# Weight quantization moved into the head loop and the column loop of a fused attention and FFN kernel

## The edit

The three quantization loops at the end of a block become helpers, and the helpers are called inside the loops of the block: at the start of each head one chunk of the down weights and one of the gate weights, and at the start of each `oc` two chunks of the up weights. The number of chunks, their sizes, the tiles and the instructions of a chunk stay.

```diff
+            def emit_wq_chunk(kind, c):
+                sl = c % 2
+                if kind == "d":
+                    b.dma("sp", f"p2wd{sl}", lambda e, c=c, sl=sl: e.dma_start(
+                        out=wdst[sl][:], in_=wdT[c * 128:(c + 1) * 128, :]),
+                        writes=[f"p2_wd{sl}"])
+                else:
...
+                b.op("dve", lambda e, sl=sl, kind=kind: e.tensor_scalar(
+                    qa2[:], wdst[sl][:], taucol[kind][:], None, ALU.is_gt),
+                    reads=[f"p2_wd{sl}", f"taucol_{kind}"], writes=["p2_qa"])
+                b.op("dve", lambda e, sl=sl, kind=kind: e.tensor_scalar(
+                    qb2q[:], wdst[sl][:], ntaucol[kind][:], None, ALU.is_lt),
+                    reads=[f"p2_wd{sl}", f"ntaucol_{kind}"], writes=["p2_qb"])
+                b.op("dve", lambda e, sl=sl: e.tensor_tensor(
+                    wqd_sb[sl][:], qa2[:], qb2q[:], ALU.subtract),
+                    reads=["p2_qa", "p2_qb"], writes=[f"p2_wqd{sl}"])
+                if kind == "d":
+                    b.dma("act", f"p2wdo{sl}", lambda e, c=c, sl=sl: e.dma_start(
+                        out=wqd_h[c * 128:(c + 1) * 128, :], in_=wqd_sb[sl][:]),
+                        reads=[f"p2_wqd{sl}"])
...
             for hh in range(H):
+                emit_wq_chunk("d", blk * 16 + hh)
+                emit_wq_chunk("g", blk * 16 + hh)
                 pp = hh % 2
...
-            for k in range(16):
-                wc = blk * 16 + k
-                sl = wc % 2
-                b.dma("sp", f"p2wd{sl}", lambda e, wc=wc, sl=sl: e.dma_start(
...
-            for k in range(16):
-                c = blk * 16 + k
-                rt, cq = c % 16, c // 16
-                sl = c % 2
...
+            def emit_wu_chunk(c):
+                rt, cq = c % 16, c // 16
+                sl = c % 2
+                b.dma("sp", f"p3wu{sl}", lambda e, rt=rt, cq=cq, sl=sl: e.dma_start(
...
+                b.dma("act", f"p3wuo{sl}", lambda e, rt=rt, cq=cq, sl=sl: e.dma_start(
+                    out=wqu_h[:, rt:rt + 1, cq * 1024:(cq + 1) * 1024],
+                    in_=wqu3[sl][:]),
+                    reads=[f"p3_wqu{sl}"])
+
             for oc in range(16):
+                emit_wu_chunk(blk * 32 + 2 * oc)
+                emit_wu_chunk(blk * 32 + 2 * oc + 1)
                 pp = oc % 2
                 b.dma("act", f"p3x{pp}", lambda e, oc=oc, blk=blk, pp=pp: e.dma_start(
                     out=xT_t[pp][:],
...
-            for k in range(32):
-                c = blk * 32 + k
-                rt, cq = c % 16, c // 16
-                sl = c % 2
-                b.dma("sp", f"p3wu{sl}", lambda e, rt=rt, cq=cq, sl=sl: e.dma_start(
...
```

More of the change, by code:

```diff
@@ L567, in build_program @@
                     writes=[("p2_q",)])
+            def emit_wq_chunk(kind, c):
[6 more added lines that the diff above has]
+                    rt, cq = c % 16, c // 16
+                    b.dma("sp", f"p2wd{sl}", lambda e, rt=rt, cq=cq, sl=sl: e.dma_start(
+                        out=wdst[sl][:], in_=wgT[rt * 128:(rt + 1) * 128,
+                                                 cq * 2048:(cq + 1) * 2048]),
+                        writes=[f"p2_wd{sl}"])
+                b.op("dve", lambda e, sl=sl, kind=kind: e.tensor_scalar(
[11 more added lines that the diff above has]
+                        reads=[f"p2_wqd{sl}"])
+                else:
+                    rt, cq = c % 16, c // 16
+                    b.dma("act", f"p2wdo{sl}", lambda e, rt=rt, cq=cq, sl=sl: e.dma_start(
+                        out=wqg_h[:, rt:rt + 1, cq * 2048:(cq + 1) * 2048],
+                        in_=wqd_sb[sl][:]),
+                        reads=[f"p2_wqd{sl}"])
             for hh in range(H):
+                emit_wq_chunk("d", blk * 16 + hh)
+                emit_wq_chunk("g", blk * 16 + hh)
                 pp = hh % 2
@@ L748, in build_program @@
                     writes=[("p3_ofm",)])
+            def emit_wu_chunk(c):
+                rt, cq = c % 16, c // 16
+                sl = c % 2
+                b.dma("sp", f"p3wu{sl}", lambda e, rt=rt, cq=cq, sl=sl: e.dma_start(
+                    out=wust3[sl][:], in_=wuT[rt * 128:(rt + 1) * 128,
+                                              cq * 1024:(cq + 1) * 1024]),
+                    writes=[f"p3_wu{sl}"])
+                b.op("dve", lambda e, sl=sl: e.tensor_scalar(
+                    qa3[:], wust3[sl][:], taucol["u"][:], None, ALU.is_gt),
+                    reads=[f"p3_wu{sl}", "taucol_u"], writes=["p3_qa3"])
+                b.op("dve", lambda e, sl=sl: e.tensor_scalar(
+                    qb3[:], wust3[sl][:], ntaucol["u"][:], None, ALU.is_lt),
+                    reads=[f"p3_wu{sl}", "ntaucol_u"], writes=["p3_qb3"])
+                b.op("dve", lambda e, sl=sl: e.tensor_tensor(
+                    wqu3[sl][:], qa3[:], qb3[:], ALU.subtract),
+                    reads=["p3_qa3", "p3_qb3"], writes=[f"p3_wqu{sl}"])
+                b.dma("act", f"p3wuo{sl}", lambda e, rt=rt, cq=cq, sl=sl: e.dma_start(
+                    out=wqu_h[:, rt:rt + 1, cq * 1024:(cq + 1) * 1024],
+                    in_=wqu3[sl][:]),
+                    reads=[f"p3_wqu{sl}"])
             for oc in range(16):
+                emit_wu_chunk(blk * 32 + 2 * oc)
+                emit_wu_chunk(blk * 32 + 2 * oc + 1)
                 pp = oc % 2
```

## The program it belongs to

```python
# layer: windowed attention with rotary positions, layer norm, then a ternary-weight FFN
x = _layernorm(x + attn(x, Wq, Wk, Wv, Wo))           # 16 heads of 128, window 512
x = _layernorm(x + ffn(x, w_gate, w_up, w_down))      # 2048 -> 8192 -> 2048

def _quant_weight(w):
    scale = jnp.mean(jnp.abs(w)) + EPS
    return jnp.clip(jnp.round(w / scale), -1.0, 1.0), scale
def _quant_act(x):
    s = jnp.max(jnp.abs(x), axis=-1, keepdims=True) / 127.0 + EPS
    return jnp.clip(jnp.round(x / s), -128.0, 127.0), s
def _qlinear(x, w):
    wq, ws = _quant_weight(w); xq, xs = _quant_act(x)
    return jnp.einsum('bsi,oi->bso', xq, wq) * xs * ws
ffn = lambda x: _qlinear(silu(_qlinear(x, w_gate)) * _qlinear(x, w_up), w_down)
```

## Where the time went without the edit

| | before |
|---|---|
| time, median of 2 runs (lowest, highest) | 11532.09 us (11466.28, 11597.89) |
| the profiled execution: time | 11481.1 us |
| its span, slowest core | 11479.4 us |
| busy in the span: PE | 5264.2 us (46%) |
| busy: DVE | 4284.0 us (37%) |
| busy: ACT | 966.4 us (8%) |
| chain that ended last: DMA, PE, DVE, ACT | 37%, 29%, 21%, 6% |
| granted TensorE clock, mean of core 4 | 0.683 |

### Its profile

One profiled execution on the slowest core, in us unless ns is written; L12 is line 12 of the kernel. 1 busy time (PEld: TensorE's weight loads), 2 busy tenths in 40 slices (PEclk: granted clock), 3 DMA queues, 4 the chain that ended last, 5 costly groups with the idle time before them and its releaser, 6 DMA issues.

```text
span 11479.4 us, 63269 instructions; the slowest of 8 cores (11427.4 to 11479.4 us)
## 1 busy us (share of the span) xinstructions
PE 5264.2 (46%) x19252; PEld 1940.2 (17%) x19252; DVE 4284.0 (37%) x5733; ACT 966.4 (8%) x1616; POOL 15.5 (0%) x73
## 2 busy tenths in 40 slices
PE   4555554232332312320269999962434333425731
PEld 1222220000000000110024444420111111102310
DVE  5666322424233335335434444432333333320012
ACT  0000001011111100100100000000000000000002
POOL 0000000000000000000000000000000000000000
PEclk9888775555555555665679999975556555657865
DMA  7755640413223163233232222212121222122222
GB/s 222 203 167 165 194 140 23 144 60 114 91 82 122 47 198 100 63 110 119 85 116 78 81 74 76 76 60 66 46 54 45 54 42 54 46 68 86 84 81 75
DMA packets 571939, 1093.41 MB, mean 95 GB/s; under 512 B 50506, under 2 KB 318923, under 8 KB 552911
## 3 DMA queue, kind: packets, MB, share of 16 engines
q1 hardware_dynamic: 465620, 917.35, 28.1%
q10 hardware_dynamic: 105984, 172.01, 4.2%
HBM read 791.34 MB, written 297.82 MB: 95 GB/s over the span
## 4 chain that ended last, share of the span: by engine, by line
DMA 37%; PE 29%; DVE 21%; ACT 6%; issue 5%; SPq 1%; DVEq 1%; ACTq 0%; POOL 0%; POOLq 0%
DMA p_hl<-h_h 8%; PE p_g L975 8%; PE p_u L986 8%; PE p_dn L1166 4%; DMA p_wqd<-wqd_h 3%; DMA p_wt<-wdT 3%; DMA p_wu<-wuT 3%; DMA p_wt<-wgT 3%; DMA p_wt<-wuT 2%; ACT p_pt L597 2%; PE p_pr L757 2%; DMA p_wd<-wgT 2%; DVE p_redc L298 2%; PE p_sm L619 2%; DVE p_rec L630 2%
## 5 line engine op out<-in xcount | busy, mean ns | idle before, releaser
L1166 PE MATMUL p_dn<-p_hqr,p_wqd 128*128 128x512 bf16 x2048 | 905.1, 621 | 1518.4 <-DVE p_hqr L1147 1518.4
L975 PE MATMUL p_g<-p_xq,p_wqg 128*128 128x512 bf16 x4096 | 907.6, 380 | 7.4 <-POOL p_probe L961 7.4
L986 PE MATMUL p_u<-p_xq,p_wqu 128*128 128x512 bf16 x4096 | 904.9, 379 | 0.0
L417 PE MATMUL p_qps<-p_xfm,p_whalf 128*128 128x512 bf16 x2304 | 589.1, 408 | 243.5 <-DVE p_whalf L401 166.7
L757 PE MATMUL p_pr<-p_ofm,p_wo 128*128 128x512 bf16 x1024 | 275.0, 430 | 925.3 <-DMA p_ofm<-ofm_h 925.3
L1135 DVE TENSOR_TENSOR p_qt<-p_hl,p_s2ib 128x512 f32<-128x512 f32 x256 | 177.2, 692 | 1265.9 <-DMA p_hl<-h_h 1265.9
L1166 PEld LDWEIGHTS p_dn<-p_hqr,p_wqd 128*128 128x128 bf16 x2048 | 262.8, 137 | 2163.5 <-issue 2163.5
L298 DVE TENSOR_REDUCE p_redc<-p_wt 128x1 f32<-128x1024 f32 x384 | 467.6, 1218 | 409.3 <-DMA p_wt<-wdT 227.1
L1166 PE MATMUL p_dn<-p_hqm,p_wqd 128*128 128x512 bf16 x2048 | 451.6, 384 | 322.7 <-DMA p_hqm<-hq_h 322.7
L592 PE MATMUL p_sc<-p_q,p_k 128*128 128x128 bf16 (+3 forms) x512 | 242.5, 474 | 696.4 <-DMA p_q<-qrot_h 672.3
L619 PE MATMUL p_sm<-p_pt,c_ones_bf 128*1 128x128 bf16 (+3 forms) x512 | 217.6, 425 | 640.5 <-DVE p_pt L600 531.5
(11 more groups left out here) (195 smaller groups left out, 5118.1 us busy)
## 6 DMA issues: line engine op xcount, KB each, us to landing
p_wt<-wgT SPq DMA_DIRECT2D x128, 512.0 KB, 4.2
p_wt<-wuT SPq DMA_DIRECT2D x128, 512.0 KB, 4.4
p_wt<-wdT SPq DMA_DIRECT2D x128, 512.0 KB, 4.7
p_wd<-wdT SPq DMA_DIRECT2D x64, 1024.0 KB, 7.7
p_wd<-wgT SPq DMA_DIRECT2D x64, 1024.0 KB, 7.7
p_wu<-wuT SPq DMA_DIRECT2D x128, 512.0 KB, 5.0
h_h<-p_h SPq DMA_DIRECT2D x128, 512.0 KB, 3.9
p_hl<-h_h SPq DMA_DIRECT2D x256, 256.0 KB, 3.7
```

Source lines behind the costliest of these rows:

```text
L417: e.matmul(q_ps[pp][:], whalf[:, ic * 1024 + ol * 128: ic * 1024 + (ol + 1) * 128], xfm[:, ic * T + tb: ic * T + tb + WIN], start=(ic == 0 ...
L975: b.op("pe", lambda e, ic=ic, sl=sl, t0=t0, half=half, q2=q2: e.matmul(g_ps[half][:, q2 * 512:(q2 + 1) * 512], wqg[sl][:, ic * 256 + woff: ...
L986: b.op("pe", lambda e, ic=ic, sl=sl, t0=t0, half=half, q2=q2: e.matmul(u_ps[half][:, q2 * 512:(q2 + 1) * 512], wqu[sl][:, ic * 256 + woff: ...
L1166: b.op("pe", lambda e, ic=ic, hq_ap=hq_ap, ohc=ohc: e.matmul(dn_ps[ohc][:], wqd_sl[:, ic * 1024 + ohc * 128: ic * 1024 + (ohc + 1) * 128], ...
```

## Forecast, written ahead of the run

VectorE and the chunk loads were taken to set the pace in the quantization stretches. Terms of 160 - 542 + 230, about -150 us, from the median 11532 gave a forecast of 11400 us, range 11230 to 11560.

## On the chip

Faster: a run takes 0.73% less time than it did.

| | before | with the change |
|---|---|---|
| time, median (lowest, highest) | 11539.75 us of 40 runs (11466.23, 11780.61) | 11455.16 us of 41 runs (11390.77, 11643.45) |
| ratio to before | 1 | 0.9927, 95% interval 0.9908 to 0.9947 |
| span of the profiled execution, slowest core | 11479.4 us | 11440.7 us |
| busy: PE, DVE, ACT | 5264.2, 4284.0, 966.4 us | 5330.8, 4272.8, 965.9 us |
| chain that ended last: DMA, PE, DVE, ACT | 37%, 29%, 21%, 6% | 36%, 27%, 23%, 5% |

The ratio is worth 0.0073 x 11540 = 84 us, and its interval 61 to 106 us. Busy times hardly move; the times of the two stages that were edited do, in opposite directions. The table gives the mean of the eight cores in the two profiled executions.

What follows compares the result with a forecast made beforehand.

Steps and rivals of the forecast that it cites:

- the sum: Whole kernel: 160 us added in stage 2, 542 us removed and 230 us added in stage 3, about -150 us.
- Stage 2 loses its double buffer: Stage 2, each head: d and g chunks share a slot, so the g load starts only after d's two compares, 2.5 us.
- The price of that, 2.5 us a head and 160 us: Stage 2: a pair takes about 12.6 us instead of 10.1, 2.5 us more, times 64 heads, plus 160 us.
- In a head the pair hides nothing: Stage 2, each head: VectorE's queue is serial and ScalarE's exponentials follow both chunk stores, so the pair lies between two heads.
- The strongest other way: Stage 2: competing g loads land at the 11.4 us maximum, 5.4 us more on 64 heads, 345 us; 11,750 us in all.
- Stage 3 loses the stretches and the waits behind them, 542 us: Stage 3: four blocks lose the 110 us stretch, three also the 34 us wait for the next block, 542 us.
- The column grows from 6.9 to 10.5 us: Stage 3 column loop: two chunks 4.2 us, issue 0.8, x landing 4.8, add 0.7; times 64, plus 230 us.
- the forecast's aside on the clock: Stage 3 column loop: TensorE will idle more and its 0.90 clock may fall; no size given.

## Review

### Why the prediction was right, and which terms were off

The forecast was 11400 us, 1.1% faster, as the balance of a gain in stage 3 and a loss in stage 2. The kernel took 11455 us where it had taken 11540 (ratio 0.9927): the direction, the balance and the mechanism held, and the size was 84 us where the sum had about 150. **The main cause of the result:** in stage 3 the quantization of the up weights and a wait for the next block went under work that had to be done anyway, which took 247 us off; and in stage 2 the two chunks of a head, one of the down weights (d) and one of the gate weights (g), were given the same buffer slot, and the stage took 178 us more. With the change in stage 3 alone the kernel took 11319.83 us (0.9813 of before), with the change in stage 2 alone 11790.85 us (1.0204); stage 2 itself took 2793.7 us there, 179 us more than before.

- *Stage 2 loses its double buffer, since d and g of a head share a slot: right, and shown.* With one slot for d and one for g, and nothing else altered, stage 2 fell from 2792 to 2478 us, under the 2615 us of before, and the kernel to 11114.53 us (0.9641 of before).
- *The price of that, 2.5 us a head and 160 us: near (178 us), but with the wrong parts.* The step took the g load at 6.0 us to landing; its median was 5.1, and the wait for it 254.7/64 = 4.0 us. What it left out is that the slot is an output tile too: the d store took 7.9 us to land (median), and g's subtract waited for it, 113.5 us in all. So a pair cost 13.1 us and not 12.6; that two errors had opposite signs made the term look better than it was.
- *In a head the pair hides nothing, as VectorE runs in order and the exponentials stand behind both stores: right for VectorE's work.* With own slots a head still took 32.5 us against 24.6 before, 7.9 us more, the length of the pair's own six operations. The loads are another matter: with own slots VectorE waited for no g load, so a pair cost less in the head than the 10.1 us of the old stretch.
- *The strongest other way, g loads at the 11.4 us maximum and 11,750 us: it did not come.* No chunk load of stage 2 on the profiled core took over 8.9 us, and no g load over 6.3.
- *Stage 3 loses the stretches and the waits behind them, 542 us: near.* On the slowest core of either execution, the time from the last add of x in a block to the first of the next (at the end, to the gate projection) shrank by 411 us at the three block boundaries and 102 us at the end, 513 us. Of the 29 us that are missing, 14 lie in the first columns of blocks 2 to 4, whose two chunks and x load still stand in the open behind the activation quantization. The rest: stretch and wait were 141 us behind blocks 2 and 3, in place of 144, and the end lost 102 us in place of 110.
- *The column grows from 6.9 to 10.5 us, because the x load stands behind both chunk stores: right in cause, short in size.* A column took 11.0 to 11.3 us. The term that was mis-sized is the landing of the x load, put at 4.8 us; its median was 5.4, where it had been 2.7 before. With the x load emitted ahead of the chunks, and nothing else altered, a column took 7.0 us, stage 3 1083 us and the kernel 11259.42 us (0.9730 of before). That also settles the forecast's aside on the clock: it fell from 0.90 to 0.77 in the column loop, a mean of stretches at its two levels (0.5, 1.2 GHz, and 1.0, 2.4 GHz), while TensorE idled some 5 us a column, and was 0.86 without the wait.

The three misses all go the same way: 18 us in stage 2, 29 us of removal, and about 40 us of columns (64 x 0.6), 87 us in all. Between the sum (150 us) and the stages of the two profiled executions (247 - 178 = 70 us) lie 80 us, and between the sum and the result (84 us) 66 us.

The Trainium skill, Perfetto Trace Analysis, section "Optimization Strategy", says that where the most contended engine changes between regimes, interleaving them may help. This case's runs bear that out for stage 3 (247 us); interleaved in the same way, stage 2 lost 178 us, and with one slot index altered it gained 137 us (2615 - 2478).

### What to carry to other kernels

When work of two kinds is merged into one loop, write down the order in which it now takes its buffers: a slot index that alternated within each kind can name the same slot twice in a row, and then the load buffer and the store buffer both turn into waits. And look at what the merged work is put in front of on every in-order queue: a small load issued behind stores that wait for another engine costs its whole landing time in each turn, and moving one emission ahead gave back more here (265 us in stage 3) than the whole change had gained (84 us). Work hid here only under an engine that the chain waited for, as under TensorE in stage 3; between steps of a dependent chain, as in a head, VectorE's work added its full length (7.9 us), and only its loads were hidden.

### What the runs showed of the hardware that was not expected

The landing of a 256 KB load differed with what was in flight (medians): 2.7 us in the column loop before, 5.4 us behind two 256 KB stores of the same engine with 512 KB loads under way from SyncE, and 4.6 us when issued ahead of the stores with the same transfers around it. The DMA share in the windows of the column loop was 0.13, 0.54 and 0.78, so the share alone does not put them in order. The Trainium skill, DMA: Bandwidth & Descriptors, section "Issuing engines are not separate DMA queues", says that DMAs started by ScalarE, SyncE or GpSimd run on the same 16 DMA engines and interleave. The 4.6 us agree with it: with no chunk store of its column ahead of it in ScalarE's order, the load still took 1.9 us more than before the change. What made the other 0.8 us, with the stores ahead, no run shows.

In the kernel with the change in stage 2 alone, the gate and up projections, which no edit touches, took 1909 and 1910 us on cores 2 and 3 and 1763 to 1764 us on the other six, from the first to the last matmul of the gate projection. The windows of cores 2 and 4 over that stage, columns as above:

```profile
6050.00:7950.00 1900.00, 1889.16 (x7963) 829.10 (x8124) 776.34 (x633) 135.52 (x128) 13.73 (x62) 0.92 0.24 69
```

```profile
6020.00:7770.00 1750.00, 1741.56 (x7948) 792.45 (x8108) 775.32 (x632) 135.83 (x128) 12.37 (x61) 1.00 0.25 75
```

The granted TensorE clock was 0.92 there and 1.00 on core 4, with the same work. The 0.92 is a mean: for 824 us of the stage core 2 was granted 0.81, a third value, and otherwise 1.00 but for some 3 us, while core 0 of the same die was at 1.00 but for 5 us. One such stretch, on cores 2 and 0:

```profile
6100.00:6270.00 170.00, 168.85 (x636) 70.47 (x648) 61.54 (x50) 10.57 (x10) 1.22 (x6) 0.81 0.24 68
```

```profile
6100.00:6270.00 170.00, 170.00 (x789) 77.11 (x788) 73.86 (x60) 12.81 (x13) 1.42 (x7) 1.00 0.27 80
```

The kernel with the x load ahead showed the same two cores at 1934 us. So a span was 150 us longer on two cores, in a stage that no edit touches; why their clock fell, no run shows. The comparison of stages, core by core, is what tells this from the change.
